# Two mixture-of-experts layers: tiles gathered from token order, results added to x by DMA

## The diff under test

`disp` and `ybuf` go. h is stored in token order (`hbuf`). The routing builds, from the slot of each (token, choice), a one-hot of its tile and one of its place in the tile; a product on TensorE turns them into a table of the token of each slot (`idx`) and one of its weight (`wts`). GpSimd gathers the rows of each tile from `hbuf` by `idx`, ScalarE scales the expert's output by `wts` as it copies it from PSUM, and GpSimd adds it with an indirect DMA to `out`, which holds a copy of x. Stage E reads `out` with plain DMAs; stage G is gone. Stage F turns rows in tiles of 128, all five of an expert in the last quarter of the expert before, the loops over experts are unrolled, and the hidden block behind the last expert is left out.

```diff
-TXR = 80
-NST = CAP // TXR
+NTX = CAP // P
+TURNS = ((0, 1), (2, 3), (4,), ())
+XRD = 2
...
-        disp = nc.dram_tensor("disp", (PADROWS, D), F32, kind="Internal").ap()
-        ybuf = [nc.dram_tensor(f"ybuf{l}", (ROWS + P, D), F32, kind="Internal").ap() for l in range(2)]
+        hbuf = [nc.dram_tensor(f"hbuf{l}", (HROWS, D), F32, kind="Internal").ap() for l in range(2)]
...
+            def copy_x(b):
+
+                sp.dma_start(out[b * T:(b + 1) * T, :], x[b * TB:(b + 1) * TB].rearrange("j p d -> (j p) d"))\
+                  .then_inc(s_xo, 16)
...
-            def load_rows(t, p):
-                static_wait(sp, d_tx, t - 1)
-                sp.dma_start(xr[p][:, :], disp[bass.ds(t * P, P), :]).then_inc(d_xr[p], 16)
...
-                for k in range(2):
-                    for j in range(j0, j1):
-                        g.indirect_dma_start(disp[0:ROWS, :], bass.IndirectOffsetOnAxis(slot[l][:, k, j:j + 1], 0),
-                                             h_rows[:, j, :], None, bounds_check=ROWS - 1, oob_is_err=False)\
-                         .then_inc(s_sc[l], 16)
...
+            stage_ended(pl, end_c[0])
+            pl.wait_ge(s_idx, 1)
+
+            def gather_d(t):
+
+                n = t % XRD
+                if t >= XRD:
+                    pl.wait_ge(d_tx, t - XRD + 1)
+                g.indirect_dma_start(xr[n][:, :], None, hbuf[0][:, :],
+                                     bass.IndirectOffsetOnAxis(idx[0][:, t:t + 1], 0),
+                                     bounds_check=HROWS - 1, oob_is_err=False).then_inc(d_xr[n], 16)
+
+            def scatter_d(t):
+
+                pl.wait_ge(d_ye, t + 1)
+                if t >= 1:
+                    pl.wait_ge(d_yo, 16 * t)
+                g.indirect_dma_start(out[:, :], bass.IndirectOffsetOnAxis(idx[0][:, t:t + 1], 0), yb[t % 2][:, :], None,
+                                     bounds_check=HROWS - 1, oob_is_err=True, compute_op=ALU.add).then_inc(d_yo, 16)
...
             def stage_d(i, cond):
                 if cond:
...
                     pl.wait_ge(c_nb, i + 1)
                     g.tensor_tensor(cD["nf"][:, :], cD["nf"][:, :], cD["nb"][:, :], ALU.add).then_inc(c_s1, 1)
                 lo_dn(2 * i + 1, 1)
+                if i >= 1:
+                    scatter_d(2 * i - 2)
+                if 2 * i + 3 < NG:
+                    gather_d(2 * i + 3)
                 if cond:
                     pl.wait_ge(c_db, i + 1)
                     g.tensor_tensor(cD["df"][:, :], cD["df"][:, :], cD["db"][:, :], ALU.add).then_inc(c_s2, 1)
                     pl.wait_ge(c_s2, i + 1)
                     g.tensor_tensor(cD["dd"][:, :], cD["df"][:, :], cD["dd"][:, :], ALU.add).then_inc(c_den, 1)
                 lo_dn(2 * i + 2, 0)
+                if i >= 1:
+                    scatter_d(2 * i - 1)
+                if 2 * i + 4 < NG:
+                    gather_d(2 * i + 4)
...
-            gather(0)
-            scatter(1)
-            scatter(2)
             stage_ended(pl, end_c[1])
+            pl.wait_ge(s_idx, 2)
+
+            def gather_f(e):
+
+                for j in range(NTX):
+                    if e >= 1:
+                        pl.wait_ge(f_tx, NTX * (e - 1) + j + 1)
+                    g.indirect_dma_start(xg[j][:, :], None, hbuf[1][:, :],
...
+            def scatter_f(e, j):
+
+                t = NTX * e + j
+                static_wait(pl, f_yo, 16 * t)
+                pl.wait_ge(f_ye, t + 1)
+                g.indirect_dma_start(out[:, :], bass.IndirectOffsetOnAxis(idx[1][:, t:t + 1], 0), yo[j][:, :], None,
+                                     bounds_check=HROWS - 1, oob_is_err=True, compute_op=ALU.add).then_inc(f_yo, 16)
...
+            for j in range(NTX):
+                scatter_f(E - 1, j)
+            pl.wait_ge(f_yo, 16 * NG)
             stage_ended(pl, end_f)
-            gather(1)
...
-                s.activation(yb[p][:, :], YD[:, :], ACT.Copy).then_inc(d_ye, 1)
-                act.wait_ge(d_ye, t + 1)
-                act.dma_start(ybuf[0][bass.ds(t * P, P), :], yb[p][:, :]).then_inc(d_yo[p], 16)
+                static_wait(act, d_yo, 16 * (t - 1))
+                s.activation(yb[p][:, :], YD[:, :], ACT.Copy, scale=wts[0][:, bass.ds(t, 1)]).then_inc(d_ye, 1)
...
+            def slot_tokens(n):
+
+                l, j0, j1 = ROUTE[n]
+                for k in range(2):
+                    pe.wait_ge(s_oh, 2 * n + k + 1)
+                    for j in range(j0, j1):
+                        last = m.matmul(IDXB[l], ohlo[l][:, k, j, :],
+                                        idxv[l][:, k, j, :, :].rearrange("p n g -> p (n g)"),
...
             ranks(0)
+            slot_tokens(0)
             stage_ended(pe, end_c[0])
+            slot_weights(0)
...
+                    v.tensor_tensor(ohlo[l][:, k, js, :], lof[:, k, js].unsqueeze(2).to_broadcast([P, nj, P]),
+                                    iota_c[:, :].unsqueeze(1).to_broadcast([P, nj, P]), ALU.is_equal)\
+                     .then_inc(s_oh, 1)
...
             choose(0)
             place(0)
+            one_hots(0)
+            tokens_of_slots(0)
+            stage_ended(dve, end_c[0])
+            weights_of_slots(0)
```

More of the change, by code:

```diff
@@ L85, in adaln_moe_kernel @@
         one8 = sb("one8", [P, E], F32)
+        iota_c = sb("iota_c", [P, P], BF16)
+        part_i = sb("part_i", [P, 1], I32)
+        part = sb("part", [P, 1], F32)
+        padrow = sb("padrow", [P, 1], F32)
+        jrel = sb("jrel", [P, KJ], F32)
+        sloti = sb("sloti", [P, 2, NT], I32)
+        hif = sb("hif", [P, 2, NT], F32)
+        lof = sb("lof", [P, 2, NT], F32)
+        prel = sb("prel", [P, 2, NT], F32)
+        wpart = sb("wpart", [P, 3, 2, NT], BF16)
+        idx = [sb(f"idx{l}", [P, NG], I32) for l in range(2)]
+        wts = [sb(f"wts{l}", [P, NG], F32) for l in range(2)]
         par = sb("par", [P, 5 * KD + 2 * KD * E], F32)
@@ L182, in adaln_moe_kernel, with tables @@
         rtb = at(110, "rtb", [P, TB, P], F32)
[L184 to L188, removed]
+        xin = [at(64 + 2 * i, f"xin{i}", [P, D], F32) for i in range(8)]
+        rin = [at(80 + 2 * i, f"rin{i}", [P, D], F32) for i in range(8)]
         sgx = [at(100 + 2 * i, f"sgx{i}", [P, D], F32) for i in range(2)]
-        osb = [at(104 + 2 * i, f"osb{i}", [P, D], F32) for i in range(4)]
+        def tables(kb, l):
+            return (at(kb, f"ohlo{l}", [P, 2, NT, P], BF16), at(kb + 8, f"ohhi{l}", [P, 2, NT, NG], BF16),
+                    at(kb + 11, f"idxv{l}", [P, 2, NT, 2, NG], BF16), at(kb + 16, f"wtsv{l}", [P, 2, NT, 3, NG], BF16))
+        ohlo, ohhi, idxv, wtsv = zip(tables(0, 0), tables(32, 1))
         XTh = at(64, "XTh", [P, 2, KD, CAP], F32R)
@@ L228, in adaln_moe_kernel @@
         s_zout = sem("zero_filled")
+        s_xo = sem("x_to_out")
+        s_hs = [sem(f"h_stored{i}") for i in range(2)]
+        s_oh, s_idxp, s_idx = sem("slot_one_hots"), sem("slot_tokens_summed"), sem("slot_tokens")
+        s_wv, s_wtp, s_wt = sem("weight_terms"), sem("slot_weights_summed"), sem("slot_weights")
         s_const = sem("pool_constants")
@@ L264, in adaln_moe_kernel @@
         d_dn, d_ye = sem("D_down_done"), sem("D_y_copied")
-        d_yo = [sem(f"D_y_stored{i}") for i in range(2)]
+        d_yo = sem("D_y_added")
         c_in = sem("D_chunk_in")
@@ L349, in _ @@
             store_e(B - 1, 3)
+            for b in range(B):
+                copy_x(b)
+            store_h(B - 1)
             for p in range(2):
@@ L412, in _, with load_x1 @@
                 sp.wait_ge(d_rdn[p], 16 * (NG // 2 + 1 - p))
-                sp.wait_ge(d_xr[p], 16 * (NG // 2 + 1 - p))
+            sp.wait_ge(s_xo, 16 * B)
             stage_ended(sp, end_d)
[L417 to L423, removed]
+            def load_x1(j):
+                n = j % 8
+                sp.dma_start(xin[n][:, :], out[j * P:(j + 1) * P, :]).then_inc(e_x[n], 16)
                 b0 = j // TB * KD
@@ L426, in _ @@
                              ratio_d[b0:b0 + KD, :, j % TB, :].rearrange("c p f -> p c f")).then_inc(e_r[n], 16)
+            for j in range(8):
+                load_x1(j)
+            for j in range(NT):
+                sp.wait_ge(e_h, j + 1)
+                sp.dma_start(hbuf[1][j * P:(j + 1) * P, :], h_rows[:, j, :]).then_inc(s_hs[1], 16)
+                if j + 8 < NT:
+                    load_x1(j + 8)
+            sp.wait_ge(s_hs[1], 16 * NT)
             stage_ended(sp, end_c[1])
@@ L572, in stage_d @@
                 lo_dn(2 * i + 2, 0)
[L574 to L577, removed]
-            stage_ended(pl, end_d)
[L580 to L593, removed]
@@ L595, in _ @@
-            gather(0)
-            scatter(1)
-            scatter(2)
-            stage_ended(pl, end_c[1])
-            def lo_w(part, wh_sem, wl_sem, c, p):
+                if i >= 1:
+                    scatter_d(2 * i - 1)
+                if 2 * i + 4 < NG:
+                    gather_d(2 * i + 4)
+            pl.wait_ge(s_xo, 16 * B)
```

(227 more changed lines are left out.)

223 lines of the change are left out of this document (98 added, 125 removed).

## The computation

```python
# layer 0 (h is its input)
probs = softmax(rms_norm(h) * D ** (-0.5) * router_scale @ gate_w)
w, idx = top_k(probs, 2)
w = w / sum(w, axis=-1, keepdims=True)
...
hh = jnp.einsum('nd,edf->nef', xf, gate_up)
gate, up = jnp.split(hh, 2, axis=-1)
y = jnp.einsum('nef,efd->ned', gelu(gate) * up, down)
out = jnp.einsum('ne,ned->nd', combine * per_expert_scale, y)
# layer 1
gate_vals, expert_idx = top_k(softmax(xr @ Wg), K)
kept = pos < C
...
h = relu(jnp.einsum('ecd,edf->ecf', dispatched, w1))
expert_out = jnp.einsum('ecf,efd->ecd', h, w2)
...
out = jnp.einsum('ks,ksm->sm', combine_weights, rerouted)
```

## Baseline

| | |
|---|---|
| time, median of 3 runs | 1642.36 us (1640.89 to 1643.76) |
| profiled execution | 1641.01 us, span 1639.1 us |
| TensorE matmul busy | 1220.3 us (74%), granted clock 0.93 on average |
| VectorE, ScalarE, GpSimd busy | 781.2 us (48%), 613.5 us (37%), 711.5 us (43%) |
| DMA moved | 230.27 MB |

### Its profile

How to read it: one execution, slowest core, us unless ns; L and a number is a source line. 1 busy time by engine, 2 the same in 40 slices (tenths; PEclk the granted TensorE clock), 3 DMA queues, 4 the chain that set the end, 5 groups by cost and what they waited for, 6 DMA issues and landing times.

```text
span 1639.1 us, 23832 instructions
## 1 busy us (share of the span) xinstructions
PE 1220.3 (74%) x6005; PEld 1037.5 (63%) x6006; DVE 781.2 (48%) x1275; ACT 613.5 (37%) x1076; POOL 711.5 (43%) x510
## 2 busy tenths in 40 slices
PE   0123602999898898654199999899989999899950
PEld 0023601877687777454189899788878888788950
DVE  8999540788888887264111211122332222222235
ACT  5755510343443444341122332233543343334430
POOL 5665345334333334176323333244453444344556
PEclk9999999999999999855599999999999999999985
DMA  6444043352453464294422222232442233324348
GB/s 217 173 159 156 13 179 141 97 180 102 144 180 130 148 231 153 81 360 167 141 86 93 104 104 89 93 104 108 154 173 94 109 127 118 127 90 146 140 143 262
DMA packets 80050, 230.27 MB, mean 140 GB/s; under 512 B 9545, under 2 KB 17737, under 8 KB 69488
## 3 DMA queue, kind: packets, MB, share of 16 engines
q1 hardware_dynamic: 55920, 171.51, 30.1%
q0 software_dynamic: 10240, 32.66, 5.5%
q10 hardware_dynamic: 13824, 25.17, 4.0%
HBM read 269.27 MB, written 66.85 MB: 205 GB/s over the span
## 4 chain that ended last, share of the span: by engine, by line
PE 56%; DVE 16%; issue 12%; DMA 6%; POOL 4%; ACT 2%; DVEq 2%; POOLq 1%; ACTq 0%; SPq 0%
PE bank L1013 22%; PE bank L1036 21%; PE bank L934 8%; POOL disp L538 3%; PE bank L861 3%; DMA y2g<-ybuf,slot 2%; DMA rgu<-gu 2%; DVE A_nf L1149 1%; DVE A_dd L1143 1%; DVE A_nf L1115 1%; DVE A_db L1115 1%; ACT wgu L710 1%; DVE A_nb L1115 1%; DVE D_rat L1386 1%; DVE wgu L1333 1%
## 5 line engine op out<-in xcount | busy, mean ns | idle before, releaser
L603 POOL TENSOR_TENSOR wcl<-wrw,wch 128x1024 fp32r<-128x1024 f32 x131 | 313.0, 2390 | 480.5 <-ACT wch L801 480.5
L1462 DVE SCALAR_TENSOR_TENSOR htl<-bank,hth 128x512 fp32r<-128x512 f32 (+1 forms) x258 | 132.0, 553 | 438.2 <-ACT hth L809 438.2
L809 ACT ACTIVATE hth<-bank 128x512 fp32r<-128x512 f32 (+1 forms) x258 | 112.6, 489 | 385.3 <-PE bank L1013 385.3
L1013 PE MATMUL bank<-XTh,wch 128*128 128x512 f32 (+2 forms) x644 | 232.5, 361 | 4.1 <-issue 3.7
L1013 PE MATMUL bank<-XTh,wcl 128*128 128x512 f32 (+2 forms) x644 | 225.8, 351 | 0.0
L1013 PE MATMUL bank<-XTl,wch 128*128 128x512 f32 (+2 forms) x644 | 225.6, 350 | 0.0
L1036 PE MATMUL bank<-wch,htl 128*128 128x512 f32 x512 | 200.7, 392 | 0.0
L1036 PE MATMUL bank<-wcl,hth 128*128 128x512 f32 x512 | 200.3, 391 | 0.0
L1036 PE MATMUL bank<-wch,hth 128*128 128x512 f32 x512 | 199.5, 390 | 0.3 <-issue 0.2
L934 PE MATMUL bank<-wgu,xth 128*128 x592 | 168.0, 407 | 16.5 <-DVE tick L1336 9.3
L801 ACT ACTIVATE wch<-wrw 128x1024 fp32r<-128x1024 f32 x131 | 138.9, 1061 | 41.8 <-DMA wrw<-wc 41.8
(11 more groups left out here) (198 smaller groups left out, 2109.3 us busy)
## 6 DMA issues: line engine op xcount, KB each, us to landing
rgu<-gu SPq DMA_DIRECT2D x42, 2048.0 KB
wrw<-wc SPq DMA_DIRECT2D x66, 1024.0 KB, 5.0
rdn<-dn SPq DMA_DIRECT2D x41, 1024.0 KB
disp<-zero SPq DMA_DIRECT2D x12, 960.0 KB, 5.0
xg<-disp SPq DMA_DIRECT2D x72, 160.0 KB, 3.8
xr<-disp SPq DMA_DIRECT2D x41, 256.0 KB, 2.7
ybuf<-yb ACTq DMA_DIRECT2D x40, 256.0 KB, 2.0
ybuf<-yo ACTq DMA_DIRECT2D x40, 256.0 KB, 2.2
```

The source lines that it names most:

```text
L603: g.tensor_tensor(part(wcl, p), part(wrw, p), part(wch, p).bitcast(F32), ALU.subtract)\
L809: s.activation(hth[p][:, c:c + n], HB[h][:, 0:n], ACT.Relu).then_inc(f_hh, 1)
L1013: last = m.matmul(HB[h][:, 0:n], w1c(w, wp)[:, k, sub * P:(sub + 1) * P], a[:, xp, k, c:c + n], start=(k == 0 and i == 0), stop=(k == KD - ...
L1462: v.scalar_tensor_tensor(htl[p][:, c:c + n], HB[h][:, 0:n], 0.0, hth[p][:, c:c + n].bitcast(F32), ALU.max, ALU.subtract).then_inc(f_hl, 1)
```

## Measured

The edit cost 8.4% of the run time.

The changed kernel takes 1779.24 us (median of 4 runs, 1777.36 to 1783.06) against 1643.06 us before on the same chip: ratio 1.0837, 95% interval 1.0813 to 1.0862. It is slower by 136 us, where +27 was forecast.

What follows compares the result with a forecast made beforehand. It took TensorE as the limit in layer 0's expert stage, stalled by late gathers; 115 + 5 - 15 - 33 - 28 - 17 = +27 us gave 1668 us, between 1605 and 1720.

Steps and rivals of the forecast that it cites:

- the side: Whole kernel: slower with chance 0.70, faster with 0.27, the same with 0.03; sum of terms +27 us.
- the cost of this stage: Layer 0's expert stage: forecast +120 us, from +115 for the pairs and some 5 for serial scatter-adds.
- the stall of a pair: Layer 0's expert stage: TensorE stands 7.5 us in each of fifteen pairs with a chunk, about 113 us; +115 in all.
- The late rows: Layer 0's expert stage: gather of tile 2i+3 follows chunk i's scan sum; rows land about 405.5, wanted at 398.06.
- the forecast's sum: Landing of a pair's late rows in layer 0: 400.5 + 1.3 + 3.4, given as about 405.5.
- the adds only at the end of the stage: End of layer 0's expert stage: the serial scatter-adds end it some 5 us later.
- Routing to the first product: Layer 0, routing to first tile: one-hots, product and weight reload replace 32 scatters in a 68 us stretch, -15 us.
- the stretch between the layers: Between layers: 32 gathers and 32 scatters, a 105 us stretch, become plain loads, tables and five gathers, -33 us.
- the end: Kernel's end: the 48 us tail of gathers and sums becomes five serial scatter-adds, 5 to 6 us each, -28 us.
- the expert stage of layer 1: Layer 1: 35 turns of 128 rows replace 64 of 80, and the unused last hidden block goes, -17 us.
- the strongest counter-case: Layer 0's pairs: other waits overlap the late gather, a pair loses 3 us, not 7.5; about 1600 us; faster had 0.27.

## Review

### Why the prediction was right on the side and wrong on the size

**The main cause, stated outright.** The change lost 136 us because in layer 0's expert stage GpSimd issues the gather of a tile's rows and the weighted add of an earlier tile's output behind its wait for VectorE's scans. The stage went from 414.5 to 636.6 us, where the forecast let it grow by 120. The other stretches together gave 80 us, where the forecast had 93. With nothing changed but the place of these DMAs in GpSimd's program, gathers and adds both ahead of the waits, the kernel took 1572.2 us instead of 1779.2, 4.4% less than the kernel before. So the side was forecast for a right reason, and the step that failed is the cost of this stage: the stall of a pair was priced too low, the clock was given no term, and the wait for the landed adds was left out of the pairs.

**The late rows: mechanism right, price too low.** The forecast was that TensorE would stand 7.5 us in each pair of tiles because the rows of tile 2i+3 are gathered only after the numerator scans of chunk i. That is what happens; moving only the gathers took 102 us off. With the adds early as well, the late gathers alone made a pair 31.8 us instead of 21.8, which is 10 us and not 7.5, and the kernel 1728.1 us (one run) instead of 1572.2. But the way from the end of the sum to the rows was priced at 4.7 us (1.3 us for the DMA ahead of the gather and 3.4 us for the gather to land), and in a pair of the changed kernel's trace it takes 6.7 us, from 342.5 to 349.25: the scatter-add ahead holds GpSimd 1.6 us, the ticks and gaps 0.8 us more, and the gather lands 4.4 us after its start, which is also the median. The 3.4 us came from one gather at the end of the kernel before, and it is the shortest landing among the 32 gathers of its line, where the median is 5.4 (the last line is least, median and most, in us):

```profile
L590 POOL DMA_INDIRECT y1g<-ybuf,slot x32: 994/1020/1542, 693.7 to 1629.3; - x32
DMA to landing us min/median/max: 3.4/5.4/6.9
```

(A slip in the forecast's sum went the other way: in the trace of before the sum of the scans ends at 400.5 and TensorE turns the rows at 398.06; 400.5 + 4.7 is 405.2, not 405.5, so by its own figures a pair lost 7.2 us.) In the stretch of the pairs, which is that of the 15 intervals between the 16 sums, TensorE stood 158.6 us for rows, 10.6 a pair. A pair went from 21.7 to 33.8 us, so the pairs cost 181 us where 115 was forecast.

**The clock was left out.** In the stage the granted clock fell from 0.97 to 0.80 as a mean between its two levels, 1.2 and 2.4 GHz. The first products behind a stall run slow: four matmuls took 2.07 us after a wait of 9 us and 1.17 us without one, and the whole hidden product took 7.4 us where one without a stall took 5.7.

```profile
351.10 2.07 PE L996 MATMUL bank<-wgu,xth 128*128 x4 [0.74 <-issue]
...
362.29 1.17 PE L996 MATMUL bank<-wgu,xth 128*128 x4
```

The 1221 matmuls of the line with most of the expert products were busy 331.4 us instead of 305.7 (the stage of the changed kernel, then of the one before), and all of TensorE's work in the stage 407.9 instead of 371.6. So some 26 to 36 us of the loss are clock.

```profile
262.40:899.00 636.60, 331.41 (x1221) 254.21 (x1221) 0.80 0.34 92
```

```profile
277.50:692.00 414.50, 305.69 (x1221) 234.47 (x1221) 0.97 0.41 141
```

That the clock is consequence and not cause is shown by the kernel with both moves: it has the same matmuls and is back at 0.97. The Trainium skill, "TensorE: Matmul & The Clock Gate", Part 1, says that the throttled state is the default and that activity releases it; in this stage the trace agrees, at 0.80 with stalls and 0.97 without. Ahead of the stage the profile's clock does not fit its durations: it reads 1.00 up to 262 us, but a 128x128 turn there took 433 ns in the mean, as long as in the stretch between the layers, where it reads 0.50 (430 ns), and a turn without a wait in the stage took 272 (mean ns is the second number behind the bar).

```profile
L897 PE MATMUL bank<-ident,A_rat 128*128 128x128 f32 x64 | 17.8, 433 | 149.4 <-DVE A_rat L1221 149.4
L897 PE MATMUL bank<-ident,h_rows 128*128 128x128 f32 x64 | 17.6, 430 | 31.6 <-DVE h_rows L1550 31.6
L897 PE MATMUL bank<-ident,ga 128*128 128x128 f32 x72 | 10.8, 272 | 0.0
```

**A second gate was not seen.** The forecast had ScalarE's wait for landed adds nowhere; it priced the adds only at the end of the stage, at 5 us. In truth ScalarE may copy a tile's output only after the add of the tile two before has landed (5.0 us from issue in the median); that add is issued behind the same scans, and ScalarE's later copies, which TensorE needs, stand behind it in order. ScalarE waited 193 us for it in the changed kernel, and 308 us once the gathers were early and no longer hid it. Moving only the adds took 51 us off; with the gathers already early it took off 105 (1677.1 to 1572.2). In the tiles behind the last chunk, where no scan is left, there is a ring: the tick for the down weights, which waits for ScalarE; the add; its landing; ScalarE's copy; the next tick. This stretch grew from 69 to 111 us, 41 us that the forecast had at 5. In it TensorE stood 21.4 us for rows and 7.9 us for `atl`. With both moves the stretch is 80 us. Most of the 11 us still missing lie behind the last copy: two adds one after another end the stage some 11.5 us after it, where the store of the kernel before landed in 2.0.

```profile
678.62 1.59 POOL L558 DMA_INDIRECT out<-yb,idx  x1 [3.62 <-ACT yb L790]
685.10 1.56 POOL L558 DMA_INDIRECT out<-yb,idx  x1 [4.89 <-issue]
```

How the 41 us divide between the ring's parts was not tried by itself.

**The gains outside the expert stages were right.** Routing to the first product came 15 us sooner (forecast 15), the stretch between the layers 35 us (33), the end 25 us (28). The 32 scatters of about 1.3 us each, with their gaps, filled the chain that ended last from 223 to 267.5 us in the kernel before, and GpSimd was busy 71.2 us of the 125.6 between the layers, mostly with 32 gathers and 32 scatters. Their place is taken by two products with one-hots. At the end five adds run one after another, 5.5 to 6.2 us apart, where the forecast had 5 to 6, for which it named no row:

```profile
1748.39 1.55 POOL L625 DMA_INDIRECT out<-yo,idx  x1 [10.22 <-ACT yo L885]
1754.17 1.55 POOL L625 DMA_INDIRECT out<-yo,idx  x1 [4.23 <-DMA out<-yo,idx]
1759.69 1.54 POOL L625 DMA_INDIRECT out<-yo,idx  x1 [3.97 <-DMA out<-yo,idx]
1765.32 1.56 POOL L625 DMA_INDIRECT out<-yo,idx  x1 [4.09 <-DMA out<-yo,idx]
1771.54 1.55 POOL L625 DMA_INDIRECT out<-yo,idx  x1 [4.65 <-issue]
```

One gain was mis-sized: the expert stage of layer 1 gave 5 us, not the 17 that fewer turns and the hidden block left out were to bring. TensorE was busy 735.1 us there after 738.8. The 22.2 us that it had stood before turns of 80 rows are gone, but it now waits 6.8 us for the split weights, 6.1 for `htl` and 4.2 for the zeroed banks. No run tried these waits one by one.

**What the strongest counter-case said.** The forecast's own case for the other side was that a pair would lose 3 us, because the stall would overlap with other waits. TensorE had hardly any slack: it was busy 320.5 us of 351.5 in that stretch before. So here the stall did not hide; it added, and brought the clock down with it.

### What to carry to other kernels

Before moving a load to an engine that also computes, read where in that engine's program it will stand, and take the time of the event it stands behind: the number of buffers says nothing if the issue itself comes late. Look for the return path too: whoever waits for the completion (here the copy that frees the output buffer) is in the same loop, and when two gates hang on one event, undoing one can show half the price of both or less: here 102 and 51 us of 207. A change that gains in four stages and loses in one may be one reordering away from a gain.

### What the runs showed of the hardware

An indirect DMA of 128 rows of 2 KB that adds to DRAM held GpSimd 1.6 us and landed in 5.0 us (median of the 40 in layer 0's stage, 4.5 to 7.5), against 1.09 us and 4.4 us (3.5 to 10.8) for a gather of the same size. One after another they ran 5.5 to 6.2 us apart at the end of the kernel. That the add cannot be moved off GpSimd is from the Trainium skill, "DMA: Bandwidth & Descriptors", SWDGE vs HWDGE vs iDMA, which gives accumulation in a DMA to GpSimd alone; no run here tried another engine.
